# V of the second block projected ahead of Q and K of the first, in an eight-core attention and coupling-network kernel

## What was changed

The dense chunks of the first 16 slots come in another order and in other slots: four in each of the slots 0 to 7, in the order V of block 0, V of block 1, Q of block 0, K of block 0; none in the slots 8 to 15. GpSimd's load of x of block 1 waits for the first cast where it waited for the last; it still stands behind GpSimd's wait for the sixth cast, its mask loads and its memsets. The load of the output weights waits for the last cast, where it waited for the gathered V of block 0.

```diff
-R0 = [3] * 4 + [2] * 10 + [0] * 2
+R0 = [4] * 8 + [0] * 8
+R0_ORD = [("V", 0), ("V", 1), ("Q", 0), ("K", 0)]
...
         elif r == 0:
             for ch in range(sum(R0[:p]), sum(R0[:p + 1])):
-                add_dense("VQKV"[ch // 8], ch // 24, ch % 8, t)
+                add_dense(*R0_ORD[ch // 8], ch % 8, t)
...
         def load_x(b):
             if b == 1:
-                g.wait_ge(sCV, 14)
+                g.wait_ge(sCV, 1)
...
         load_x(1)
-        g.wait_ge(dVl[0], 256)
+        g.wait_ge(sCV, 14)
         g.dma_start(wfc[:, :], dwfc.ap()).then_inc(dWF, 16)
```

## The computation

```python
Q = (x @ Wq.T).reshape(b, s, h, hd)
K = (x @ Wk.T).reshape(b, s, h, hd)
V = (x @ Wv.T).reshape(b, s, h, hd)
scores = jnp.einsum('bshd,bstd->bsht', Q, K) / math.sqrt(hd)
attn = jax.nn.softmax(scores, axis=-1)
out = jnp.einsum('bsht,bstd->bshd', attn, V).reshape(b, s, dm)
return out @ Wfc.T
...
gf = _global_net(x.mean(axis=1, keepdims=True), ...)
out = x
for _ in range(NUM_CYCLES):
    tf = _coupling_net(out, ...)
    combined = 0.7 * gf + 0.3 * tf
    coupling = BASE_COUPLING + adaptive_range * (combined - 0.5) * 2.0
    out = out + coupling * _twist(out)
...
x = _layernorm(x + attention(x), axis=-1)
x = _layernorm(x + ffn(x), axis=-1)
```

## Where the time went without the edit

| what | before |
|---|---|
| median of 3 runs (lowest to highest) | 1120.99 us (1114.82 to 1122.71) |
| profiled execution, its time | 1116.31 us |
| its span on the slowest core | 1114.4 us |
| TensorE busy | 1011.8 us, 91% of the span |
| ScalarE busy | 780.3 us, 70% |
| VectorE busy | 696.8 us, 63% |
| granted TensorE clock, mean of core 4 | 0.974 |
| spans of the 8 cores | 1104.9 to 1114.4 us |

### One profiled run, no edit

How to read it: one execution, slowest core, us unless ns; L and a number is a source line. 1 busy time by engine, 2 the same in 40 slices (tenths; PEclk the granted TensorE clock), 3 DMA queues, 4 the chain that set the end, 5 groups by cost and what they waited for, 6 DMA issues and landing times.

```text
span 1114.4 us, 22138 instructions; the slowest of 8 cores (1104.9 to 1114.4 us)
## 1 busy us (share of the span) xinstructions
PE 1011.8 (91%) x5942; PEld 507.8 (46%) x5942; DVE 696.8 (63%) x1230; ACT 780.3 (70%) x2068; POOL 140.9 (13%) x337
## 2 busy tenths in 40 slices
PE   0876999999999999999999799999999999999970
PEld 0323555555555555555555444444343434344320
DVE  1211567777777776677778748283929293847884
ACT  0323778877778878778788767577767777678675
POOL 0000000000000000000001010232213040407022
PEclk9997999999999999999999899999999999999995
DMA  8999859578685855848566430305151332321128
GB/s 220 214 198 157 171 144 200 132 167 191 179 174 140 175 148 137 177 133 188 145 171 158 114 77 1 83 14 152 39 134 57 101 91 80 110 77 39 56 67 312
DMA packets 212387, 148.23 MB, mean 133 GB/s; under 512 B 132247, under 2 KB 189847, under 8 KB 210590
## 3 DMA queue, kind: packets, MB, share of 16 engines
q1 hardware_dynamic: 209902, 132.24, 46.3%
q0 software_dynamic: 2368, 14.58, 7.6%
HBM read 94.23 MB, written 50.37 MB: 130 GB/s over the span
## 4 chain that ended last, share of the span: by engine, by line
PE 70%; DVE 9%; issue 7%; DMA 5%; ACT 5%; SPq 4%; DVEq 0%; ACTq 0%; POOL 0%; POOLq 0%
PE D L353 47%; PE S L375 6%; PE AV L375 3%; PE T L375 3%; PE T L283 2%; PE S L270 2%; PE AV L298 2%; DVE tmp L963 2%; PE X L393 2%; SPq L1347 2%; DMA F<-wq 2%; PE D L393 1%; DMA F<-wv 1%; ACT h L627 1%; PE X L309 1%
## 5 line engine op out<-in xcount | busy, mean ns | idle before, releaser
L553 ACT ACTIVATE Pe<-S,nm 128x128 bf16<-128x128 f32 x512 | 181.3, 367 | 20.4 <-DVE nm L882 15.1
L353 PE MATMUL D<-xT,w 128*128 128x512 bf16 x768 | 183.8, 379 | 0.6
L353 PE MATMUL D<-wv,xT 128*128 128x512 bf16 x512 | 125.7, 394 | 40.8 <-DVE wv L1021 29.1
L882 DVE TENSOR_REDUCE nm<-S 128x4 f32<-128x512 f32 x128 | 88.2, 689 | 87.3 <-PE S L270 86.8
L375 PE MATMUL S<-h,w 128*128 128x512 bf16 x384 | 115.0, 381 | 11.7 <-ACT h L627 11.4
L353 PE MATMUL D<-xT,wk 128*128 128x512 bf16 x512 | 121.9, 383 | 3.8 <-DVE wk L1021 3.8
L353 PE MATMUL D<-wfc,attT 128*128 128x512 bf16 x512 | 122.4, 383 | 0.0
L353 PE MATMUL D<-xT,wq 128*128 128x512 bf16 x512 | 121.3, 382 | 0.0
L353 PEld LDWEIGHTS D<-xT,w 128*128 128x128 bf16 x768 | 74.2, 98 | 89.9 <-issue 2.9
L553 ACT ACTIVATION_READ_ACCUMULATOR Pe<-S,nm 128x1 f32 x512 | 104.6, 204 | 0.0
L892 DVE TENSOR_TENSOR Pn<-Pe,rl 128x512 bf16<-128x512 bf16 x128 | 88.7, 693 | 23.7 <-DVE rl L888 23.3
(11 more groups left out here) (170 smaller groups left out, 1724.2 us busy)
## 6 DMA issues: line engine op xcount, KB each, us to landing
xr<-xr SPq DMA_DIRECT2D x32, 512.0 KB, 5.9
s_scr<-s SPq DMA_DIRECT2D x32, 512.0 KB, 4.3
sL<-s_scr SPq DMA_DIRECT2D x28, 512.0 KB, 5.1
out<-oT SPq DMA_DIRECT2D x28, 384.0 KB, 4.6
QX<-Qs SPq DMA_DIRECT2D x32, 256.0 KB, 4.5
V<-v_scr SPq DMA_DIRECT2D x128, 64.0 KB
x_scr<-x1T SPq DMA_DIRECT2D x32, 256.0 KB, 3.8
xT<-x_scr SPq DMA_DIRECT2D x32, 256.0 KB, 4.4
```

What stands on the lines that cost most here:

```text
L353: mm = te.matmul(out, l, r, start=(k == 0), stop=(k == 7))
L553: ins = a.activation(Pe[u % 2][:, g * 128:(g + 1) * 128], S[u % 2][:, g * 128:(g + 1) * 128], AF.Exp, bias=nm[:, j:j + 1], scale=1.0, accu ...
L882: v.tensor_reduce(nm[:, j:j + 4], S[u % 2][:, :].rearrange("p (g t) -> p g t", g=4), AX.X, ALU.max, negate=True).then_inc(sNM, 1)
```

## Forecast, written ahead of the run

With TensorE almost gapless from about 115 us, the prologue's chain through K of the first block was taken as the bound. K 10 us later, less 2 us given back, made +8 us: 1129 us, range 1119 to 1138.

## On the chip

The edit cost 2.4% of the run time.

The changed kernel took 1146.2 us, median of 10 runs, against 1120.4 us for the kernel before, run beside it: a ratio of 1.0237, 95% interval 1.0219 to 1.0255. It is 26 us slower; 1129 us was forecast, with a range up to 1138. A few executions in which the cores of one die or of both ran at a lower clock are left out of the ratios.

What follows compares the result with a forecast made beforehand.

Steps and rivals of the forecast that it cites:

- The direction: Whole kernel: slower, by +8 us; chances 0.28 slower by over 1%, 0.67 within 1%, 0.05 faster by over 1%.
- the chain: Prologue: K of the first block, then shuffles, V gathers and pk load set when VectorE takes its first maximum, 102.70 us.
- The step that failed: Prologue: x of the second block goes out after 32.6 us, takes 14 to 18 us, lands at 46 to 52 us.
- The size of V on the path: TensorE ahead of Q and K: 64 matmuls for V of the second block, about 14 us.
- The stretch behind K: From the end of K to pk landing: 22.7 us before the change; the sum has no term for its growth.
- the two missed steps: Prologue: x of the second block landing at 46 to 52 us, and 22.7 us from K to pk kept unchanged.
- The time given back: First scores to first transpose: without V's matmuls it shrinks from 6.7 to about 4.6 us, giving back 2 us.
- The strongest way to the other side: Behind K: if x and V traffic made the 22.7 us long, 10 us remain, kernel near 1116 us; no separate chance given.
- The last K cast: Prologue: at 75.00 us before, moved back 5 to 10 us by the x traffic, which just fits.

## Looking back

### Why the prediction was wrong

The direction and the chain were right, the size was not: 8 us were forecast and 26 us (2.4%) measured.

**The main cause of the outcome is the order.** With x early and the output weights loaded late in both, the kernel took 1121.6 us with V of the second block behind K and 1141.7 us with it ahead of Q: 20.0 us, or 1.0041 against 1.0219 of the time before. With the output weights loaded early, as in the change, putting V back behind K won only 11 us (1135.1 against 1146.2), because the weights then run beside the K shuffles; so both moves had to be put back to return to within 0.4% of before. The first scores, the gathers of V and the load of pk, for which VectorE waits ahead of its first maximum, all follow the end of K. Between the end of K and the first transpose some 28 us pass in which TensorE has nothing else to do, and before the change V of the second block was done there. The change put these 64 matmuls, and the wait for their x, ahead of K: averaged over the cores K ends at 101.9 us in place of 76.1, and the stretch behind it, now 32.5 us, holds hardly any TensorE work. The slots of these matmuls were moved together with their order, and no run has one without the other; the order is named because TensorE ran Q and K back to back in both kernels but for waits on casts.

**The step that failed: when x of the second block lands.** The prediction let the load go out behind the sixth cast and the mask loads and land at 46 to 52 us, so that K would end at 90. In the changed kernel it went out at 47.87 us and landed at 59.9. GpSimd had finished its memsets at 34.5 and stood still for 13.4 us behind a drain, until its three earlier loads (of the masks and the identity) were in. In the trace of before, the same standstill can't be seen, because the load waited for the last cast anyway. TensorE stood idle 14.4 us for it, where the prediction had up to 6. With the load issued ahead of the drain it went out at 33.1 us, K ended 7.3 us earlier (average of the cores), and the kernel took 1141.2 us.

**The size of V on the path.** It was put at 14 us, the time of the 64 matmuls of Q; it took 16.75 us. Behind the idle time it began at a lowered clock: the granted clock was 0.60 on average from 46 to 60 us, in which TensorE did nothing, 0.52 from 60 to 66 and 1.00 from 66 to 105. The Trainium skill, "TensorE: Matmul & The Clock Gate", Part 1, has two levels, 1.2 GHz for an idle array and 2.4 GHz for a busy one; the trace agrees, 0.60 being mostly the lower one and 1.00 the upper.

**The stretch behind K was taken as unchanged, at 22.7 us to VectorE's first use of pk; it was 29.7.** The prediction looked at the output weights as a transfer and saw no wait that they remove. It missed that they are also a gate: x of the third block may be loaded only when they are in and K is done. Before, that put it at 120 us, behind everything; in the changed kernel it left at 105.0 us, on top of the K shuffles, which took 9.3 us to land where they took 2.5 with that load held until pk was in; the stretch from K to the first transpose then fell from 32.5 to 25.4 us and the kernel took 1139.9 us. So the load costs the changed kernel 7 us, but the growth over the kernel before is made up otherwise, as there x of the second block lay on the shuffles (8.1 us to land). Averaged over the cores, shuffles took 1.3 us more than before, gathers 2.1, and pk, from issue to use, 3.5 (3.8 before, 7.3 after). With x of the third block held pk still took 7.0 us; why it lands later in every changed kernel (5.1 to 7.3 us) is open. With that load held and x of the second block ahead of the drain it took 1135.3 us, 1.0147 of before against 1.0237, so together the two missed steps are clear of the noise; K still ended 18.8 us later than before there, with V and the rest of the wait for x ahead of it.

**The time given back** was put at 2 us, for the stretch from pk to the first transpose without V's matmuls and evictions. It is 109.66 - 102.70 = 7.0 us before and 138.00 - 134.14 = 3.9 after, so 3.1 us (2.4 averaged over the cores): right in mechanism and nearly in size.

**The strongest way to the other side**, that the stretch behind K was long because V and x ran in it, did not come about either: with V gone from it and no load beside it, it was still 24 to 25.5 us to the first transpose (27.6 with V in it), and 20 to 22 us to pk, where it was 21.9 before, all averaged over the cores; the prediction's rival had 10. A load of x beside the shuffles did make them long, 8.0 us before against 4.3 to 4.5 with none, but pk's later landing ate most of that gain.

**The last K cast moved back by 5 to 10 us** in the forecast; averaged over the 8 cores it moved by 5.0 us, from 70.7 to 75.8 (the two profiled cores have 75.00 and 75.14, since the one of before was the latest of its eight). That step held, and in no run did the last cast come late enough to hold K back in the new order. With the early x alone and all else put back, K, which there waits for its casts, ended 5 us later and the kernel took 0.4% more than before.

The sum of the profiled cores: the wait for x 14.4 and V 16.75, less 5.9 us of waits and slow matmuls that K had behind its casts before (19.7 us from the end of Q to the end of K, now 13.8) and 0.8 us by which V of the first block ended earlier, give the 24.5 us by which K moved; the stretch to pk adds 7.0 and the shorter stretch to the transpose gives back 3.1: 28.4 us, and the first transpose moved by 138.00 - 109.66 = 28.3 us. The two profiled executions differ by 30.6 us and the medians of the runs by 26, as the profiled execution of before was one of the faster ones (1116.3 us against a median of 1120.4).

What stays open is the exact share of the moved output weights. With the old order they cost 13.5 us (1121.6 against 1135.1); with the new order between nothing and 4.5 us (1.0219 against 1.0237, intervals that overlap), because K comes too late to meet them. The 13.5 us and the 11 us above compare runs on two chips; by the ratios to before on the same chip they are 1.2% and 0.8%. The drain as the cause of the standstill was shown only in part: a load placed ahead of memsets and drain goes out without delay, and the standstill ends when the last of the earlier loads has landed; a kernel with the drain removed and the memsets kept in their place was not tried.

### What to carry to other kernels

Before moving independent work ahead to fill a wait, find the longest dependent tail behind the critical result: work that already lies in the shadow of that tail is free, and placed ahead of the result it adds its length and the wait for its own input, less the waits that it fills there (here 14.4 and 16.75 us, less 5.9). Read every semaphore wait in the neighbourhood as a gate for what follows it on that engine too: loading a tensor earlier releases the next load in the same queue, and where that one lands among small transfers on the critical path it can cost far more than it is needed for (here 7 us for a load of 1 MB whose data are used later). Where a row shows an engine waiting until late, what it would have done if released earlier is not in the trace; look in the program for what else stands between its last instruction and the moved one.

### What the runs showed of the hardware

- GpSimd's standstill at a drain behind three loads that it had issued itself lasted as long as the loads. In the kernel after, the identity load was issued at 33.66 us and took 13.5 us, so it landed at 47.2, and GpSimd's next instruction, the load of x, began at 47.87; in the four other runs with that load behind the drain it waited 12.5 to 13.1 us too, and each time went on 0.7 to 0.8 us after the identity had landed. That the drain is what waits is argued from these times, not shown by a kernel without it.
- Issuing on SyncE takes longer when GpSimd's loads are in flight: the six K shuffles took 3.9 to 4.3 us to issue with none of them beside it, 7.7 to 9.2 with one 1 MB load of x, and 12.95 with the output weights; the 128 KB ones landed in 2.4 to 2.5 us (5.1 in one run) with no load beside them, in 8.1 to 9.4 with x, and in 13.2 with the output weights.
- A transfer issued earlier does not land earlier by the same amount: x of the second block took 12.1 us when issued at 47.87 and 15.6 when issued at 33.08 us, among more weight loads.
